# Perceiver layer on one core: value products over two units at once, with the context split, the opening and the tail reordered

**Trace summary.** The page is one execution under the profiler, slowest core; times in us unless marked ns, Lnnn a source line. Parts: engine busy times, 40 slices in busy tenths (PEclk is TensorE's granted clock), DMA queues, the critical chain, the costliest instruction groups (busy, mean ns, idle before and its releaser), DMA issues. The chain is left out here.

```text
span 995.7 us, 16884 instructions
## 1 busy us (share of the span) xinstructions
PE 914.9 (92%) x6009; PEld 853.4 (86%) x6009; DVE 738.5 (74%) x1463; ACT 562.0 (56%) x890; POOL 425.8 (43%) x371
## 2 busy tenths in 40 slices
PE   5999999999999999999999999999999999997400
PEld 4999999999999999999999999999999999956200
DVE  6476778667787668777786777866779777766787
ACT  3265557666666567566576565766566657654200
POOL 3564663435554334554434554433555445600000
PEclk9999999999999999999999999999999999999655
DMA  9668749554645546555456544755654586492000
GB/s 283 142 127 178 136 76 182 96 109 84 117 85 94 117 73 112 100 109 98 82 95 115 103 98 70 125 95 110 91 108 84 119 148 102 81 279 75 0 0 6
DMA packets 272707, 107.13 MB, mean 108 GB/s; under 512 B 219248, under 2 KB 264048, under 8 KB 272624
## 3 DMA queue, kind: packets, MB, share of 16 engines
q1 hardware_dynamic: 272624, 106.06, 55.4%
HBM read 54.45 MB, written 0.19 MB: 55 GB/s over the span
## 5 line engine op out<-in xcount | busy, mean ns | idle before, releaser
L1003 POOL TENSOR_TENSOR rc<-rc,rs 128x512 f32<-128x512 f32 x112 | 157.2, 1403 | 382.6 <-DVE rs L1121 382.6
L535 PE MATMUL p_kv<-wv_hi,ct_lo 128*128 128x256 f32 x784 | 222.0, 283 | 0.0
L533 PE MATMUL p_kv<-wv_hi,ct_hi 128*128 128x256 f32 x784 | 222.0, 283 | 0.0
L534 PE MATMUL p_kv<-wv_lo,ct_hi 128*128 128x256 f32 x784 | 221.9, 283 | 0.0
L1137 DVE SCALAR_TENSOR_TENSOR planes<-scores,planes 128x896 f16<-128x896 f32 x112 | 136.5, 1219 | 72.8 <-ACT planes L822 71.1
L1153 DVE CUSTOM_DVE_ANT_0 scores<-p_s,mask_sb,n_run 128x896 f32<-128x896 f32 x112 | 128.5, 1147 | 55.6 <-PE p_s L535 53.5
L533 PE MATMUL p_kv<-ct_hi,wk_hi 128*128 128x512 f32 x448 | 163.7, 365 | 5.2 <-DVE ct_lo L1088 5.2
L534 PE MATMUL p_kv<-ct_lo,wk_hi 128*128 128x512 f32 x448 | 163.7, 365 | 0.0
L535 PE MATMUL p_kv<-ct_hi,wk_lo 128*128 128x512 f32 x448 | 163.3, 364 | 0.0
L533 PEld LDWEIGHTS p_kv<-wv_hi,ct_hi 128*128 128x128 f32 x784 | 150.6, 192 | 0.0
L535 PEld LDWEIGHTS p_kv<-wv_hi,ct_lo 128*128 128x128 f32 x784 | 150.5, 192 | 0.0
(11 more groups left out here) (181 smaller groups left out, 1690.3 us busy)
## 6 DMA issues: line engine op xcount, KB each, us to landing
ctx_raw<-in_ctxT SPq DMA_DIRECT2D x49, 256.0 KB, 6.1
stage<-in_wq SPq DMA_DIRECT2D x16, 512.0 KB, 5.6
fac_all<-fac_row SPq DMA_DIRECT2D x55, 128.0 KB, 4.1
turned<-planes SPq DMA_TRANSPOSE x224, 3.0
cos_sb<-in_cosT SPq DMA_DIRECT2D x7, 448.0 KB, 3.5
sin_sb<-in_sinT SPq DMA_DIRECT2D x7, 448.0 KB, 5.3
mask_sb<-in_mask SPq DMA_DIRECT2D x14, 224.0 KB, 3.8
stage<-in_wk SPq DMA_DIRECT2D x4, 512.0 KB, 4.0
```

The lines of the kernel that those rows point to most:

```text
L533: nc.tensor.matmul(out, w_hi, x_hi, start=start, stop=False)
L534: nc.tensor.matmul(out, w_hi, x_lo, start=False, stop=False)
L535: return nc.tensor.matmul(out, w_lo, x_hi, start=False, stop=stop)
L1003: nc.gpsimd.tensor_tensor(rc[:, i // 2, f], rc[:, i // 2, f], rs[:, i // 2, f], ALU.add).then_inc(k_rotated, 1)
```

**Timings so far.**

| | before |
|---|---|
| median of 3 runs | 998.68 us (996.9 to 998.83) |
| profiled execution | 997.77 us, span 995.7 us |
| TensorE busy | 914.9 us, 92% |
| VectorE busy | 738.5 us, 74% |
| ScalarE busy | 562.0 us, 56% |
| GpSimd busy | 425.8 us, 43% |
| DMA moved | 107.13 MB, mean 108 GB/s |

**Reference program.**

```python
q = (layernorm(x) @ wq).reshape(bs, sq, 32, 128)     # then rope
k = (ctx @ wk).reshape(bs, sk, 8, 128)               # then rope, 4 query heads per key head
v = (ctx @ wv).reshape(bs, sk, 8, 128)
out = softmax(q @ k.T / sqrt(128) + mask) @ v        # per head
x = x + out @ wo
x = x + gelu(layernorm(x) @ ((w1.T @ w2.T) * sparse_mask) + b2)
x = x + mix(layernorm(x))                            # 50 sinkhorn steps on 4x4 matrices per token
```

**Modification.** A table, built ahead, now says which value piece is projected in which slot, to which bank and to which of 14 places of one array `v_parts` (high and low part side by side). In the first block pieces are as before. In each later block, values come in two sets of 7 tiles, each over two units (512 columns): the first three tiles of a set a unit sooner. The last unit's first slot so projects the next block's first tiles, and its context is split there, from a buffer of 4 tiles instead of 7. The last key piece of unit 3 moves to that slot. In the opening, ScalarE's queue loads four context tiles, the first key weights are split by halves, and the first key products take all high-by-high matmuls first; 12 transposes are put ahead of them. In the tail, two of the four `w1 x w2` products move to the last unit's first slot, parts of `wo` lie elsewhere, three of its subtractions move to GpSimd, and there are more transposes that only occupy TensorE.

```diff
+VPLACES = 2 * KT
+EARLY_V = 3
+    def quad(b, q, tiles):
+        b0, g0 = (b, 0) if q else (b - 1, 2)
+        before = [seat[b0, g0 + k, t] for k in range(2) for t in range(KT)]
+        for t in tiles:
+            u = UNITS * b + 2 * q - (1 if t < EARLY_V else 0)
+            piece(u, t if t < EARLY_V else t - EARLY_V, b, [t], [2 * q, 2 * q + 1], sorted(before[2 * t:2 * t + 2]))
...
-        ctx_raw = place("ctx_raw", [P, KT, DC, P], F32, R_RAW)
+        ctx_raw = place("ctx_raw", [P, 4, DC, P], F32, R_RAW)
...
+        def pe_project_first(pe, i):
+            pe.wait_ge(w_first_hi, 1)
+            pe.wait_ge(ctx_hi_ready, tiles)
+            for c in range(DC):
+                nc.tensor.matmul(out, wk_hi[:, c, 0:DH], ct_hi[:, c, cols], start=(c == 0), stop=False)
+            pe.wait_ge(w_first_lo, 1)
...
+            pe.wait_ge(ctx_lo_ready, tiles)
...
-        def pe_project_v(pe, b, g, i):
+        def pe_project_v(pe, u, k):
+            if p.block > b:
+                pe.wait_ge(ctx_hi_ready, KT * p.block + p.tiles[0] + 1)
+                pe.wait_ge(ctx_lo_ready, KT * p.block + p.tiles[0] + 1)
+            n = p.units * 2 * DH
+            w = slice(p.unit * 2 * DH, (p.unit + p.units) * 2 * DH)
...
+            if s == 0 and g == UNITS - 1:
+                if last:
+                    pe_mix(pe, 0)
                 else:
+                    pe_project_k(pe, b, g, 3)
+                pe_scores(pe, b, g, s, 1)
+                pe_pv(pe, h - 1, 0)
+                if last:
+                    pe_mix(pe, 1)
+                elif b == 0:
+                    pe_project_v(pe, u, values.pop(0))
+                pe_pv(pe, h - 1, 1)
+                for k in values:
+                    pe_project_v(pe, u, k)
...
+            keep_awake(12)
...
-            keep_awake(20)
+            keep_awake(36)
...
+            keep_awake(28)
...
+                elif b == NB - 1 and g == 3:
+                    for i in (2, 1, 3):
+                        wo_low(i)
```

More of the change, by code:

```diff
@@ L8 @@
+from collections import namedtuple
 from contextlib import ExitStack
+from itertools import combinations
 import concourse.bass as bass
@@ L55, in key_piece, with plan_values, piece, v_pieces @@
     return slice(KEY_AT[i % 2], KEY_AT[i % 2 + 1])
-def v_tiles(p):
-    return range(2 * p, min(2 * p + 2, KT))
 PT_TILES = (range(0, 4), range(4, KT))
+VPLACES = 2 * KT
+EARLY_V = 3
+Piece = namedtuple("Piece", "n bank block tiles unit units at step free")
+def plan_values():
+    work, seat, count = [[] for _ in range(UNITS * NB)], {}, {}
+    read_by = [0] * VPLACES
+    done = [0]
+    def piece(u, bank, block, tiles, units, places):
+        done[0] += 1
+        free = max(read_by[n] for n in places)
+        step = places[1] - places[0] if len(places) > 1 else 1
+        work[u].append(Piece(done[0], bank, block, tiles, units[0], len(units), places[0], step, free))
+        for k, n in enumerate(places):
+            t, g = tiles[k // len(units)], units[k % len(units)]
+            seat[block, g, t] = n
+            count[block, g, t] = done[0]
+            read_by[n] = 2 * (2 * (UNITS * block + g) + 1) + (1 if t in PT_TILES[0] else 2)
+    def quad(b, q, tiles):
[4 more added lines that the diff above has]
+            piece(u, t if t < EARLY_V else t - EARLY_V, b, [t], [2 * q, 2 * q + 1], sorted(before[2 * t:2 * t + 2]))
+    for u in range(UNITS * NB):
+        b, g = u // UNITS, u % UNITS
+        if b == 0:
+            for i in range(4):
+                tiles = list(range(2 * i, min(2 * i + 2, KT)))
+                piece(u, i, 0, tiles, [g], [(KT if g == UNITS - 1 else 0) + t for t in tiles])
+        elif g in (0, 2):
+            quad(b, g // 2, range(EARLY_V, KT))
+        elif g == 1:
+            quad(b, 1, range(EARLY_V))
+        if g == UNITS - 1 and b < NB - 1:
+            quad(b + 1, 0, range(EARLY_V))
+    return work, seat, count
+V_WORK, V_SEAT, V_COUNT = plan_values()
+def v_pieces(u):
+    return max(p.n for w in V_WORK[:u + 1] for p in w)
+def v_in_bank(u, bank):
+    return max((p.n for w in V_WORK[:u + 1] for p in w if p.bank == bank), default=0)
 LIFT = 32768.0
@@ L167, in perceiver @@
         WO_PARTS = len(WO_FIRST) - 1
-        wo_early = both("wo_early", [P, 7, D], R_RAW)
+        spare = sorted(V_SEAT[NB - 1, 2, t] for t in range(KT))
+        wo_at = next(c for c in combinations(spare, 3) if c[1] - c[0] == c[2] - c[1])
+        spare = [n for n in spare if n not in wo_at]
+        wo_wv0 = both("wo_wv0", [P, DC, 2, D], R_WV_LO)
+        wo_early = both("wo_early", [P, 3, D], R_RAW)
         wo_wv = both("wo_wv", [P, DC, 2, D], R_WV_HI)
@@ L368, in perceiver, with load_ctx @@
         block = ctx.enter_context(nc.Block())
+        def load_ctx(queue, b, t):
+            if b == 1 and t == 3:
+                queue.wait_ge(q_lo_ready, HKV)
+            elif b > 0:
+                before = KT * b + t - 4 if t >= 4 else t if b == 1 else KT * (b - 1) + (t + 4 if t < 3 else 3)
+                queue.wait_ge(ctx_hi_ready, before + 1)
+                queue.wait_ge(ctx_lo_ready, before + 1)
+            queue.dma_start(raw_of(b, t),
+                         A["ctxT"][:, bass.ds(b * BK + t * P, P)].rearrange("(c p) n -> p c n", p=P)
+                         ).then_inc(ctx_loaded[t], 16)
         @block.sync
@@ L453, in _ @@
                         load_stage(3 * (h + 3) + r)
+                if h == HKV - 1:
+                    load_mask(1)
+                turn_probs(h, 0)
                 if h == HKV - 2:
                     load_rope(1)
[L456 to L459, removed]
+                turn_probs(h, 1)
                 row_of_factors(h)
@@ L462, in _ @@
                 if h == HKV - 3:
[L463 to L467, removed]
+                    for t in range(4):
+                        load_ctx(sp, 1, t)
+                if h == HKV - 2:
+                    for t in range(4, KT):
+                        load_ctx(sp, 1, t)
             def sp_block(b):
                 for h in range(HKV):
+                    if h == HKV - 1:
+                        load_mask(b + 1)
+                    turn_probs(HKV * b + h, 0)
                     if h == HKV - 2:
                         load_rope(b + 1)
[L474 to L477, removed]
+                        load_ctx(sp, b + 1, 4)
+                        load_ctx(sp, b + 1, 5)
+                    turn_probs(HKV * b + h, 1)
                     row_of_factors(HKV * b + h)
-                    for t in range(2 * h, min(2 * h + 2, KT)):
-                        load_ctx(b + 1, t)
+                    if h < 2:
+                        for t in range(2 * h, 2 * h + 2):
+                            load_ctx(sp, b + 1, t)
+                    if h == HKV - 2:
+                        load_ctx(sp, b + 1, 6)
                     spread_factors(HKV * b + h)
@@ L535, in split_matmul @@
             return nc.tensor.matmul(out, w_lo, x_hi, start=False, stop=stop)
+        def pe_project_first(pe, i):
+            tiles = (i + 1) * KT // 2 + 1 - i
+            cols = key_piece(i)
+            out = p_kv[i][:, 0:cols.stop - cols.start]
+            pe.wait_ge(w_first_hi, 1)
[3 more added lines that the diff above has]
+            pe.wait_ge(w_first_lo, 1)
+            for c in range(DC):
+                nc.tensor.matmul(out, wk_lo[:, c, 0:DH], ct_hi[:, c, cols], start=False, stop=False)
+            pe.wait_ge(ctx_lo_ready, tiles)
+            for c in range(DC):
+                last = nc.tensor.matmul(out, wk_hi[:, c, 0:DH], ct_lo[:, c, cols], start=False, stop=(c == DC - 1))
+            last.then_inc(k_projected, 1)
         def pe_project_k(pe, b, g, i):
@@ L540, in pe_project_k @@
             head = 2 * g + i // 2
-            need(pe, v_lo_ready, 4 * (u - 1) + i + 1)
+            if u > 0:
+                need(pe, v_lo_ready, v_in_bank(u - 1, i))
+                pe.wait_ge(k_products, 4 * (u - 1) + i + 1)
+            if i < 2 and (b, g) == (0, 0):
+                pe_project_first(pe, i)
+                return
             if i < 2 and g == 0:
@@ L545, in pe_project_k @@
                 pe.wait_ge(ctx_lo_ready, tiles)
-            if i == 0 and isinstance(b, int) and b == 0:
+            if i == (2 if g == 0 else 0) and b == 0:
                 pe.wait_ge(w_lo_ready, 2 * g + 1)
@@ L553, in pe_project_k @@
             last.then_inc(k_projected, 1)
-        def pe_project_v(pe, b, g, i):
-            u = UNITS * b + g
-            pe.wait_ge(k_products, 4 * u + i + 1)
-            if i == 0 and isinstance(b, int) and b == 0:
+        def pe_project_v(pe, u, k):
+            b, g = u // UNITS, u % UNITS
+            p = V_WORK[u][k]
+            if b == 0 and k == 0:
                 pe.wait_ge(w_lo_ready, 2 * g + 2)
-            for j, t in enumerate(v_tiles(i)):
+            pe.wait_ge(k_products, 4 * u + p.bank + 1)
+            need(pe, v_lo_ready, v_in_bank(u - 1, p.bank) if k < 4 else V_WORK[u][p.bank].n)
+            if p.block > b:
```

(257 more changed lines are left out.)

167 lines of the change are left out of this document (82 added, 85 removed).

**Effect.** The kernel now needs 1.6% more time.

| | before | after |
|---|---|---|
| median | 997.79 us (996.5 to 998.83) | 1013.53 us (1011.73 to 1015.73) |
| ratio to before, 95% interval | | 1.0159 (1.0134 to 1.0185) |
| span of the profiled execution | 995.7 us | 1009.9 us |
| TensorE busy, matmuls | 914.9 us, 6009 | 914.9 us, 5057 |
| VectorE, ScalarE, GpSimd busy | 738.5, 562.0, 425.8 us | 741.8, 563.7, 438.7 us |

A forecast was written before the change was run, and what follows sets the result against it. The prediction took TensorE to bound the kernel from about 40 to 880 us. Its terms summed as 998.7 - 9 (wide products) - 3 (opening) - 3 (tail) + 2.5 (new waiting) = 986 us, range 977 to 994 us.

The forecast's parts named there:

- The wide products save 9 us: Blocks after the first: one 512-column product replaces two of 256, 0.229 for 0.238 us; 1008 pairs, about 9 us less.
- The opening saves 3 us: First key product: high parts first, loads on two queues and clock-keeping transposes shorten its 4.9 us context wait; 3 us less.
- 0.4 us of new waiting in each of six blocks, 2.5 us: Last unit's first slot: splitting the next context just ahead of its value products adds 0.4 us a block, 2.5 us.
- The tail saves 3 us: From 890 to 910 us: sparse product a slot sooner, but a large subtraction on slower GpSimd; 3 us less.
- The strongest way to the other side: Six block changes: TensorE waits about 3 us each for context or value banks, 18 us, ending near 1001 us.
- The chance of 5% given to slower: Whole kernel: chance 0.05 of slower, against 0.92 for faster by over 0.2% and 0.03 for within 0.2%.

**Why the prediction was wrong.**

Forecast was 986 us, 1.2% faster; measured was 1013.5 us, 1.6% slower than the kernel before (ratio 1.0159, 1.0134 to 1.0185). Of the some 27 us between the two, 12.6 lie at the turns from one block to the next (15.1 us lost there instead of 2.5) and 11.4 in the tail (8.4 us lost instead of 3 gained); the rest are losses of 0.6 to 1.4 us in the opening, the first block and blocks 1 to 5.

**The main cause is that TensorE waits for the next context at each turn of a block.** The change puts the next block's first value products into the last unit's first slot, and their context is split only there. In the trace TensorE waits 2.1 us in each of five turns for the context's low part, and 0.6 us for the keys' low part. VectorE is not short of time, it is busy 91 us of 120; in its queue the second masking and a plane of the probabilities stand ahead of the context, and the plane waits for ScalarE. With the first four context tiles split ahead of exponentials and planes, and the last three loaded ahead of the rope tables, the kernel took 1003.1 us (ratio 1.0048), 10.4 us less. How much of that is the order of splitting and how much the order of loads isn't shown. With only the first two tiles moved it took 1019.1 us: TensorE then waited 1.5 us for the third tile and up to 3.8 us for the last ones.

**The second cause is the tail.** A subtraction of 3584 columns went from VectorE (3.9 us) to GpSimd (7.85 us), on the way to the products with wo; put back, the kernel took 1006.4 us (ratio 1.0084), 7 us less. With both mended, and a load of 1.8 MB moved behind the transposes of probabilities that it had held up, it took 997.4 us, ratio 0.9989 (0.9974 to 1.0003): the loss is gone, the forecast gain isn't there.

Point by point:

- *The wide products save 9 us.* Right in mechanism and close in size. The distance between starts is 0.230 us, against 0.238 us for two narrow ones. Issued as narrow pairs in the same new order, the kernel took 1025.8 us, 12 us more, of which some 4 us come from more turns at half clock. The Trainium skill ("TensorE: Matmul & The Clock Gate", Back-to-back issue gap) gives N/2.4 + 2.5 ns as the warm gap of an isolated matmul; an estimate by it is 2.5 ns saved a pair and 2.5 us for 1008 pairs. The traces have 12 ns above the columns' time at 256 columns (119 against 107 ns) and 16 ns at 512 (229 against 213), and here the measurement decides: 9 ns a pair.
- *The opening saves 3 us.* It saved 2.4 us by the trace: the wait of 4.9 us for the context is down to two of 0.4 and 0.2 us, but the wait for the normalised x ahead of it grew from 6.2 to 8.3 us.
- *0.4 us of new waiting in each of six blocks, 2.5 us.* This is the step that failed. The place was right, the size was not: 2.7 us in each of five turns, 13.5 us, and 1.6 us more for a turn that fell to half clock. The first of six turns has no such wait, since 84 narrow products of the block's own values stand ahead there. The 0.4 us was worked out from no row; I had taken VectorE's share of busy time, 91 of 120 us, for slack. Slack in the mean says nothing of when a result comes: what counts is the work queued ahead of it in that one slot, which was in the diff. Two masks, a key rotation and a plane, with ScalarE's exponentials between, keep VectorE from 389.3 us to 395.5 us, and only then comes the context, while TensorE's own work in the slot ends at 394.5.
- *The tail saves 3 us.* This failed too. By the trace it lost 8.4 us against the work it has. The slower GpSimd was named and not priced: twice the time, straight in front of the product that had already waited 2.1 us for this very operand. The other part, a wait of 4.8 us for the probabilities behind the bulk load, I hadn't seen; with the load alone moved behind the transposes the kernel took 1013.0 us, no gain. The last block got only 1.9 us shorter, of the 4.9 us by which the inverse factors came sooner: the row of rescaling factors then stood behind the load, and TensorE waited longer for GpSimd's subtraction. One more turn at half clock cost 1.6 us in that profile.
- *The strongest way to the other side* was named as about 3 us of waiting at each block change, 18 us, ending at 1001. In kind and place that is what happened, 13.5 us of waiting and 1.6 us of half clock in five turns, and the tail's loss came on top. The chance of 5% given to slower was far too low.

Open in part: why the kernel with turn and tail mended isn't some 7 us below the kernel before. Its trace shows where the time is: blocks 1 to 5 took 593.0 us against 592.8, where the wide products should have taken off 7.7, and TensorE was idle there for 6.7 us, 5.4 of it waiting for the keys' low part on GpSimd. In the kernel before it was never idle there. Nothing was run that takes these waits away.

**What to carry to other kernels.**

When work of the bottleneck engine is moved sooner, list for the slot it moves to what stands ahead of its operand on each engine's queue, with durations and with the waits between engines, down to the last tile and to the load; a mean busy share of 75% need not be slack. A late operand may have others behind it: taking away the first wait may only show the next, so bring the whole set forward before judging the cause. And a move from VectorE to GpSimd is priced by the row of the same shape: here 7.85 against 3.89 us.

**What the runs showed of the hardware.**

- A short wait can cost more than itself. In the four kernels where TensorE waited 2.1 us ahead of these value products, the granted clock then fell in 9 of 20 turns (0.57 and 0.70 in stretches of 4 us, full clock around them, so partly at the lower level of 1.2 GHz), and 8.3 us of wide products took 9.9. In the kernel with only the first two tiles moved, no fall followed the five waits of 1.5 us, but one followed each of two later waits, of 2.6 and 3.8 us. In the two kernels without waits for the context, none of ten turns had one. What decides between one turn and the next isn't shown.
- GpSimd can hold up VectorE. Two subtractions of 256 columns on VectorE took 6.53 us while GpSimd subtracted 3584 columns, and 0.76 us with that one on VectorE too. The Trainium skill ("SBUF — State Buffer", SBUF: two separate sides) says that the two share a pair of ports as an exclusive lock, which a VectorE operation with two SBUF inputs needs as well against a GpSimd one that reads SBUF, and that the later one is blocked to the end of the other's instruction. The trace agrees: the first of VectorE's two started 1.9 us behind GpSimd's instruction and ended at 913.1 us, 0.3 us after GpSimd's at 912.8.
- A load of 1.8 MB issued just ahead of four DMA transposes held them back: ScalarE waited 6.3 us for the first, and with the load issued behind them it waited 1.3 us and TensorE's wait for their result, 4.8 us, was gone. A small transfer issued right behind the load then took 9.4 us to land, and 3.4 us where the load stood ahead of the transposes.
